# Reading part of the query weights later, and spreading one layer norm between the keys, in a transformer layer on eight cores

## The edit

Two edits. The steps S 8, N 8 and S 9 (the first two tiles of slice 2), which stood behind the last key of slice 1, are put one each behind the rotation of heads 12, 13 and 14 of slice 1. The reads of the query weights of heads 4 to 15, each of which waited for the key product of slice 7 that frees its place, now wait for the last key product and for the fourth query product; heads 0 to 3 are read as before.

```diff
@@ -247,8 +247,8 @@
             for h in range(4 * q, 4 * q + 4):
                 STEPS += [("K", 0, h), ("R", 0, h)] if q else []
                 STEPS += [("K", 1, h), ("R", 1, h)]
-            if q == 3:
-                STEPS += [("S", 2, 8), ("N", 2, 8), ("S", 2, 9)]
+
+                STEPS += {12: [("S", 2, 8)], 13: [("N", 2, 8)], 14: [("S", 2, 9)]}.get(h, [])
             STEPS += [("V", 0, 4 * j + q) for j in range(4)]
             if q < 3:
                 STEPS += [("V", 1, 4 * j + q) for j in range(4)]
@@ -387,7 +387,12 @@
                 for h in range(H):
-                    pool.wait_ge(k_mm, 7 * H + h + 1)
+
+                    if h < 4:
+                        pool.wait_ge(k_mm, 7 * H + h + 1)
+                    if h == 4:
+                        pool.wait_ge(k_mm, 8 * H)
+                        pool.wait_ge(q_mm, 4)
                     pool.dma_start(out=wq_sb[:, h, :, :], in_=wq_h[h]).then_inc(wq_ld[h], 16)
```

## The program it belongs to

```python
def _L0_attn_ref(x, Wq, Wk, Wv, Wo):
    q = split_heads(x @ Wq.T)
    k = split_heads(x @ Wk.T)
    v = split_heads(x @ Wv.T)
    q = _rope(q)
    k = _rope(k)
    scores = jnp.einsum('bhqd,bhkd->bhqk', q, k) / math.sqrt(dk)
    scores = jnp.where(causal[None, None], scores, -jnp.inf)
    attn = jax.nn.softmax(scores, axis=-1)
    ctx = jnp.einsum('bhqk,bhkd->bhqd', attn, v)
    ctx = ctx.transpose(0, 2, 1, 3).reshape(B, S, D)
    return ctx @ Wo.T
...
    x = x + _layernorm(_L0_attn_ref(_layernorm(x, axis=-1), Wq, Wk, Wv, Wo), axis=-1)
    x = x + _layernorm(_L0_ffn_ref(_layernorm(x, axis=-1), gate_w, up_w, down_w, gate_s, up_s, down_s), axis=-1)
```

## Where the time went without the edit

| | us |
|---|---|
| median of 3 runs | 2447.09 (2444.96 to 2447.22) |
| profiled execution, its own time | 2443.01 |
| its span, slowest core (core 2) | 2441.5 |
| spans of the 8 cores | 2428.5 to 2441.5 |
| TensorE (PE) busy | 2350.9 (96%) |
| VectorE (DVE) busy | 915.5 (37%) |
| ScalarE (ACT) busy | 575.7 (24%) |
| chain of waits: PE, DMA, DVE | 84%, 6%, 5% |

### Profiler output for the unedited kernel

How to read it: one execution, slowest core, us unless ns; L and a number is a source line. 1 busy time by engine, 2 the same in 40 slices (tenths; PEclk the granted TensorE clock), 3 DMA queues, 4 the chain that set the end, 5 groups by cost and what they waited for, 6 DMA issues and landing times.

```text
span 2441.5 us, 37739 instructions; the slowest of 8 cores (2428.5 to 2441.5 us)
## 1 busy us (share of the span) xinstructions
PE 2350.9 (96%) x14720; PEld 1224.3 (50%) x14720; DVE 915.5 (37%) x1608; ACT 575.7 (24%) x749; POOL 92.1 (4%) x192
## 2 busy tenths in 40 slices
PE   4999999999999998999999999999999999999998
PEld 2444444444444443677778744444444444444443
DVE  7334456545555570455555366110111110001134
ACT  3000211112121101577777633101110111000002
POOL 1000000000000010000000000010000000000000
PEclk9999999999999999999999999999999999999999
DMA  9983423223232185343342642483444434254445
GB/s 234 177 107 81 121 78 105 73 89 100 63 98 81 46 157 139 126 106 102 126 123 71 144 150 105 82 143 70 81 75 73 83 69 85 64 97 74 78 86 208
DMA packets 95228, 254.57 MB, mean 104 GB/s; under 512 B 9040, under 2 KB 58320, under 8 KB 82640
## 3 DMA queue, kind: packets, MB, share of 16 engines
q0 software_dynamic: 24768, 102.77, 24.9%
q1 hardware_dynamic: 70288, 149.39, 19.6%
HBM read 300.23 MB, written 54.66 MB: 145 GB/s over the span
## 4 chain that ended last, share of the span: by engine, by line
PE 84%; DMA 6%; DVE 5%; SPq 2%; issue 2%; ACT 1%; DVEq 0%; ACTq 0%; POOL 0%; POOLq 0%
PE psA L447 8%; PE psB L447 7%; PE psD L459 7%; PE psC L459 7%; PE psE L474 4%; PE psE L592 3%; PE psA L607 3%; PE psD L598 3%; PE psA L598 3%; PE psA L592 3%; PE psE L598 3%; PE psB L592 3%; PE psC L592 3%; PE psB L598 3%; PE psE L607 3%; PE psB L607 3%
## 5 line engine op out<-in xcount | busy, mean ns | idle before, releaser
L459 PE MATMUL psC<-wv_sb,lnT 128*128 128x512 bf16 x1024 | 234.5, 383 | 9.5 <-ACT vout L659 9.5
L447 PE MATMUL psA<-lnT,wk_sb 128*128 128x512 bf16 x1024 | 233.2, 383 | 10.6 <-ACT lnT L651 5.9
L459 PE MATMUL psD<-wv_sb,lnT 128*128 128x512 bf16 x1024 | 233.9, 382 | 8.3 <-ACT vout L659 8.3
L447 PE MATMUL psB<-lnT,wk_sb 128*128 128x512 bf16 x1024 | 229.5, 379 | 0.0
L447 PEld LDWEIGHTS psA<-lnT,wk_sb 128*128 128x128 bf16 x1024 | 100.7, 99 | 134.0 <-issue 16.4
L459 PEld LDWEIGHTS psC<-wv_sb,lnT 128*128 128x128 bf16 x1024 | 100.3, 99 | 130.1 <-issue 14.6
L459 PEld LDWEIGHTS psD<-wv_sb,lnT 128*128 128x128 bf16 x1024 | 100.3, 98 | 128.8 <-issue 12.0
L667 ACT ACTIVATE esb<-psB 128x1024 bf16<-128x1024 f32 x144 | 147.3, 1023 | 60.8 <-PE psB L488 60.6
L447 PEld LDWEIGHTS psB<-lnT,wk_sb 128*128 128x128 bf16 x1024 | 100.1, 98 | 120.3
L667 ACT ACTIVATE esb<-psA 128x1024 bf16<-128x1024 f32 x144 | 147.3, 1023 | 44.7 <-PE psA L488 44.4
L474 PE MATMUL psE<-lnq,wq_sb 128*128 128x512 bf16 x480 | 129.7, 381 | 1.1 <-ACT vout L659 1.1
(11 more groups left out here) (160 smaller groups left out, 2886.8 us busy)
## 6 DMA issues: line engine op xcount, KB each, us to landing
xt<-xk SPq DMA_DIRECT2D x24, 1024.0 KB, 5.8
gsb<-wg POOLq DMA_DIRECT2D x44, 512.0 KB, 5.3
usb<-wu POOLq DMA_DIRECT2D x44, 512.0 KB, 7.3
dsb<-wd POOLq DMA_DIRECT2D x44, 512.0 KB, 5.4
vsb<-v_scr SPq DMA_DIRECT2D x8, 2064.0 KB, 17.9
k_scr<-kout SPq DMA_DIRECT2D x128, 128.0 KB, 2.5
ksb<-k_scr SPq DMA_DIRECT2D x16, 1024.0 KB, 6.1
v_scr<-vout SPq DMA_DIRECT2D x117, 129.0 KB, 2.7
```

The lines of the kernel that those rows point to most:

```text
L447: mm = pe.matmul(bank[ku % 4], wk_sb[:, i, dc, :], lnT[s % 2][:, dc, :], start=dc == 0, stop=dc == DC - 1)
L459: mm = pe.matmul(bank[4 + vu % 2], lnT[s % 2][:, dc, 128 * j:128 * (j + 1)], wv_sb[:, q, dc, :], start=dc == 0, stop=dc == DC - 1)
```

## Measured

The edit saved 0.55% of the run time.

The changed kernel took 2431.61 us (median; 2429.27 to 2434.78) beside 2447.09 us of the kernel before: 15.5 us less between the medians. The ratio is 0.9945 with a 95% interval of 0.9932 to 0.9958, that is 13.5 us (10.3 to 16.6). The prediction was 2433 us. Executions in which the cores of one die ran at a much lower clock than usual are left out of every median and ratio here.

A forecast was written before the change was run, and what follows sets the result against it. TensorE, busy for 96% of the span, was taken to set the time, so only its waits pay. 6.5 + 10.7 - 3 = 14 us less, so 2433 us, 8 in 10 between 2427 and 2441.

The forecast's parts named there:

- End of the second slice: End of slice 1: TensorE's 5.1 us wait and 1.4 us of slower matmuls go; all 6.5 us expected back.
- VectorE's lag: End of slice 1: VectorE's extra work, some 7 us, is spread over six keys and taken up by four key banks.
- Last slice: Slice 7's values: nearly all of 10.7 us goes, an 8.32 us wait plus slower matmuls and a lowered clock behind it.
- 10 us earlier: Last slice: with twelve weights gone, the reload of the normalised queries should end some 10 us earlier.
- The late weights cost 3 us of wait for the first values of attention: Start of attention: twelve weights start at about 996 us while first values are landing; 3 us of new wait.
- The other course that the prediction priced: Attention: full DMA engines bring first values and third head's keys 10 us late, clock lowered, 2453 us; slower given 0.05.

## Looking back

### Why the prediction was right

The prediction forecast 14 us less, from three terms, and 15.5 us were measured between the medians, 13.5 us (10.3 to 16.6) by the ratio. Two terms were off, in opposite directions.

The main cause of the gain is that two waits of TensorE went or shrank, worth about the same, and separate: with the norm steps moved alone the kernel took 0.9970 of the time before, with the weights read later alone 0.9973, together 0.9945.

1. *End of the second slice: 5.1 us of wait and 1.4 us of slower matmuls go (6.5 us).* Right. ScalarE, in order, had stood in the roots of two tiles while the value banks waited to be emptied. Moved between the last keys, the roots were done before the first value product ended; the wait of 5.1 us is gone on every core and the granted clock there rose from 0.70 to 1.00. Alone this measured some 7.3 us (4.6 to 10.2) by the ratio, 5.9 between the medians, so 6.5 lies within what was measured. VectorE's lag was taken up by the four key banks, as forecast: no key product waited behind the moved steps.

2. *Last slice: nearly all of 10.7 us goes (8.32 us of wait and some 2.4 us of slower matmuls behind it), because without the weights the reload of the queries ends 10 us earlier.* The mechanism was right, the size was not. The loss itself was sized well: the 16 matmuls behind the wait took 6.04 us for 3.62. But the weights part alone gained some 6.6 us (3.4 to 9.7), and on the slowest core TensorE's wait went from 8.32 to 3.04 us, not to nothing. The term that was mis-sized is the "10 us earlier": the reload's two reads landed 15.7 us (median of the two) after they were asked for instead of 20.4, so 4.7 us earlier. The 46.8% of the DMA engines that the weights took is a mean over 50 us, and most of it lay ahead of the reload, which was asked for at 920.47 us. The weights' queue (q0) took 86.6% of the engines from 920 to 924 us and was gone after 928, while the reload took 23.4 us to its last landing: the two ran side by side for under 8 us (the DMA views of the kernel before, 920 to 924 us, then 928 to 930 us).

```profile
q0 software_dynamic: 150, 0.54, 86.6%
q1 hardware_dynamic: 152, 0.14, 12.7%
...
q1 hardware_dynamic: 165, 0.29, 97.7%
```

   What sets the wait is the slowest of the value stores behind the reload (the view of these stores, landing times in us; before, then after).

```profile
DMA to landing us min/median/max: 2.9/11.5/24.0
...
DMA to landing us min/median/max: 2.1/4.3/18.7
```

   On the slowest cores the longest store less the wait is the same 15.7 us within 0.1: 24.0 and 8.3 before, 18.7 and 3.0 after, 20.7 and 5.0 with the norm moved alone, 17.0 and 1.3 with the weights late alone, 22.1 and 6.5 with the weights read twice. With the four buffers of this kernel a store may take some 15.7 us to land before TensorE stands still, and taking the weights out made the longest one 5.3 us faster, not 8.3.

   The sum left out that the reload, two reads of 2 MB in front of the stores on the same queue, holds the stores up by itself. Shown: with its second half asked for six value products later, the longest store took 12.7 us at most on any core, the wait was gone on all cores, and the time from the last key product to the last value product of the slice was 55.3 us. And with the early reads put back beside the late ones the wait returned (4.5 to 6.5 us) and that time was 63.4 us. It was 64.4 us in the kernel before and 57.8 in the changed one (medians of the cores). So the early weights made about seven tenths of the lost time on the first chip (taking 55.3 us as what the slice needs), the reload the rest; on the second chip, where the wait was shorter, they made about nine tenths (62.3 us with early weights, 56.0 with late ones, 55.3 with the reload in halves too).

   The Trainium skill, "DMA: Bandwidth & Descriptors", section "Queues, rings and completion order", says that the transfers issued by SyncE go down one row of rings, taken up in order on each DMA engine, and that a DMA engine takes turns, packet by packet, between the rows that have work. The trace agrees: while both queues had work in the kernel before (920 to 924 us), they moved 150 and 152 packets, and in the changed kernel the stores were slow behind the reload in their own row (18.7 us at worst) with the other row empty.

3. *The late weights cost 3 us of wait for the first values of attention.* Not seen on any core of the changed kernel. The first values were used 16.6 us after they were asked for, 16.0 before, and in the next 40 us TensorE was busy 39.29 us, 39.30 before, though the DMA share was 1.03 instead of 0.17. The weights were asked for from 984.70 us on, but up to 990 us their queue moved 0.05 MB and the values' queue 2.13, so the values were hardly held up; no core waited for the keys of a later head. With the weights read both early and late, attention took 391.3 us beside 390.1 with the early reads alone (medians of the cores): about 1 us, less than the cores differ by. The other course that the prediction priced, first values and third head's keys 10 us late and 2453 us in all, did not come. Three cores of the changed kernel did have a longer attention, in waits of another kind (below).

The third term of 3 us that did not come and the second that fell short by about 4 us offset each other; the total was closer than its parts. On this count the forecast was partly lucky: as measured, the two parts alone give 7.3 + 6.6 = 13.9 us, each with some 3 us of uncertainty.

Open: in the changed kernel's trace four cores still waited 2.4 to 3.7 us in slice 7 and the other four 0 to 0.6; what divides them wasn't tried. And the wait in slice 7 was shorter on the second chip with the early weights (4.0 to 5.6 us) than on the first (6.9 to 8.3).

The attention of three of those four cores was also longer (393.3 to 396.5 us, the others 386.5 to 389.7), with waits ended by nothing that the page shows, most of them in its last heads, after the weights had landed. The traces point at a cause: such waits stand in all six kernels, the DMA engines were 82 to 104% busy in the 10 us ahead of each, and ahead of each of the 37 longer than 1.2 us one packet of the DMA queue named "instruction" ended, 0.8 to 1.6 us before TensorE went on (this queue has some 46 packets in the 425 us from 975 to 1400, one in 9 us). So TensorE probably waited for its own instructions, which came late through full DMA engines; no run tested it. The longest of them, on core 6 of the changed kernel (timeline, then its DMA view from 1352.0 to 1352.4 us):

```profile
1354.62 0.40 PE L510 MATMUL psD<-vsb,esb 128*128 128x129 bf16 x4 [3.56 <-issue]
...
q8 instruction: 1, 0.02, 18.9%
```

### What to carry to other kernels

A store that frees a buffer should not queue behind a large read that nobody needs yet: look at the longest landing of the small stores (24.0 us here, 2.1 when the way is free), not at the median or at the share of the DMA engines. Where removing one stream from a crowded stretch is meant to end a wait, look how long it really runs beside the others (a mean over a window hides it), and work out how long the streams that stay need by themselves; the wait goes only down to that. And an engine that works in order should get its short steps before the work that another engine waits for.

### What the runs showed of the hardware

- A gap of 3.04 us on TensorE cost more than itself: the 16 matmuls behind it took 5.30 us instead of 3.62, at 1.2 GHz, the lower of the two levels, for part of the time (mean granted clock 0.84 over those 11 us; 0.60 over the 11 us around the gap of 8.32 us before).

```profile
933.00:944.00 11.00, 8.16 (x31) 3.38 (x32) 0.00 (x0) 1.76 (x3) 0.00 (x0) 0.84 0.42 78
```

```profile
940.00:951.00 11.00, 3.48 (x9) 1.31 (x10) 0.00 (x0) 1.18 (x2) 0.00 (x0) 0.60 0.73 145
```

- Full DMA engines are not one rate: 200 GB/s while mostly the weights came in (share 1.03, in 990 to 1030 us), 312 GB/s while mostly the values were read back (share 0.98, in 983 to 990 us).

```profile
983.00:990.00 7.00, 4.90 (x44) 3.54 (x43) 4.14 (x8) 4.24 (x4) 5.30 (x11) 0.80 0.98 312
```
